# Loading pair 0's x first, splitting its query and value products, and a constant column in the second hypergraph product

## The chip, the cores and the metric

The kernel runs on all 8 cores of one Trainium2 chip. Each core works on 8 of the 64 graphs and exchanges nothing with the others. The time is that of the slowest core in device microseconds: median 106.15 us of three runs (105.44 to 106.23).

## The reference

Each of the 64 graphs has 128 nodes with 256 features and a 128 x 128 adjacency. Four residual layers follow each other, each on h = relu(layernorm(x)):

- Layer 0: q, k, v are projections of h; w is a scaled row sum of q * (adj @ (k * mask)), times the node mask; x gains softmax(w) * v, the softmax running over the nodes of a graph.
- Layer 1: attention weights adj * exp(query . key), divided by their row sums, average the values.
- Layer 2: weights exp(leaky(8 tanh((s_i + s_j) / 8))) * adj, normalised by rows and scaled by the row sums of adj, average y = h @ w.
- Layer 3: two hypergraph convolutions with the 0/1 incidence of adj, 256 to 512 and 512 to 256 wide, with relu and a layernorm over the 512 between them, plus the residual.

## The kernel before, in words

A core's eight graphs are four pairs, g = 0 to 3. Each engine follows an order of steps written out by hand (`ORDER`, L22 to L73); a step `name.g` works on pair g, and an `a` or `b` in it names one graph of the pair. Engines meet through semaphores only, and each engine takes its steps strictly in order, so whatever stands behind a waiting instruction waits too. The precise products are split: a float32 matrix is kept as a high and a low part, and each product is three matmuls per 128 rows of contraction (`split_product`, L875).

SyncE (SP) issues all input loads in the order of `"sync"` (L24) and then the stores (L288 to L297). Steps that matter here: `wqk0` (512 KB of layer-0 weights), `x_a` and `x_b` (128 KB each), `x.g` (256 KB), `adjT.g` (128 KB), `cols` (12 KB of bias columns and the mask by columns, L267), `mask_rows` (4 KB: the mask of both graphs of each pair, 2 rows of 2 KB, L275), `wv0`, `wv1`, `w2` (256 KB each), `w31`, `w32`, `adj` (512 KB each), `rows` (384 KB written, broadcast).

Layer 0 by steps. TensorE: `m0` multiplies the two weight halves (L930), `turn0` transposes H, `gather0` is adm @ H with adm = adjT * mask * rstd (L382 on GpSimd, which waits for `cols`), `project0_a/b` makes 512 columns, the query factor and the value, in one go (L994), `turn_w` turns the two score columns into rows, `turn_soft` turns the softmax back. VectorE: `w0_a/b` (L744) reduces the query part against the gathered keys; `wrow` (L751) multiplies the turned scores by `mask_rows` and takes their maximum, and waits for that load (L750); `prow` (L758) finishes the softmax; `x1` (L768) adds to x; `lo0` (L642) makes the low part of the turned H, without which `project0` can't start. ScalarE: `norm0`, `hi0`, `gathered0`, and `exp0` (L536), which waits for `wrow`.

Layer 3's end. `second_b/a` (L912) is the 512-wide product with 258 columns: 256 of the result, column 256 holding row sums, column 257 filled with zeros (L519). `turn_sq` transposes the sum of squares; `var_h` (L653 to L665) makes the variance in four small operations after that product; then come `rstd_h` on GpSimd, `z` (L671), `scatter` on TensorE, `out` (L676) and the store.

Of the kernel before, what the change touches and what calls it, by code (L numbers as in the profile page):

```python
# [7 lines left out]
ALU = mybir.AluOpType  # L8
# [20 lines left out]
        project0_b.2 project0_a.3 turn_w.2 turn1.0 gram.1 project0_b.3 mix1.0 turn_soft.2 turn_w.3 values1a.0  # L29
        turn1.1 scores1.0 values1b.0 mix1.1 turn_soft.3 values1a.1 average1.0 values1b.1 turn1.2 gram.2  # L30
        scores1.1 bw2 mix1.2 average1.1 turn2.0 values1b.2 values1a.2 turn1.3 scores1.2 hidden2.0 gram.3
        average1.2 turn_s.0 turn2.1 mix1.3 values1a.3 average2.0 values1b.3 scores1.3 turn2.2 hidden2.1
        turn_D.0 average1.3 turn_s.1 hidden2.2 gather.0 turn_s.2 average2.1 turn2.3 first_0.0 first_1.0
        turn_D.1 hidden2.3 average2.2 turn_s.3 second_b.0 gather.1 second_a.0 turn_D.2 average2.3 first_1.1
# [21 lines left out]
        norm0.0 hi_m0 hi0.0 hi_wv0 gathered0.0 norm0.1 hi_m1 hi0.1 gathered0.1 norm0.2 norm0.3 exp0.0 hi0.2  # L56
        hi_wv1 hi_w2 gathered0.2 exp0.1 hi0.3 gathered0.3 norm1.0 gram_out.0 hi1.0 exp0.2 hi_w31 norm1.1 u1.0
        gram_out.1 hi1.1 exp0.3 exp1.0 v1.0 u1.1 norm1.2 hi1.2 gram_out.2 exp1.1 v1.1 norm2.0 u1.2 norm1.3
        hi2.0 hi_w32 hi1.3 exp1.2 v1.2 norm2.1 gram_out.3 tanh2.0 y2.0 exp2.0 hi2.1 u1.3 norm2.2 exp1.3 v1.3
        hi2.2 norm3.0 scaleR.0 tanh2.1 y2.1 exp2.1 scaleH.0 hi3.0 norm2.3 tanh2.2 y2.2 hi2.3 exp2.2 relu_0.0  # L60
        hi_h_0.0 relu_1.0 hi_h_1.0 scaleR.1 norm3.1 tanh2.3 square_1.0 square_0.0 exp2.3 y2.3 hi3.1 scaleH.1
        norm3.2 scaleR.2 scaleH.2 relu_1.1 hi3.2 hi_h_1.1 relu_0.1 hi_h_0.1 norm3.3 scaleR.3 square_1.1
        square_0.1 relu_1.2 hi3.3 hi_h_0.2 relu_0.2 hi_h_1.2 square_0.2 square_1.2 relu_0.3 hi_h_0.3 relu_1.3
# [21 lines left out]
def build(nc, x, adj_in, adjT_in, cols_in, mask_rows_in, wqk0_in, wv0_in, wqk1_in, wv1_in, w2_in, w31_in, w32_in,  # L85
# [8 lines left out]
    with ExitStack() as ctx:  # L94
# [32 lines left out]
        m1_bank = [flat(3 - c, B, D + 1) for c in range(C)]  # L127
# [7 lines left out]
        wqk0 = raw[0][:, :].rearrange("p (w c d) -> p w c d", w=2, c=C)  # L135
# [22 lines left out]
        def parts(name, shape):  # L158
# [47 lines left out]
        s_wqk0, s_wqk1, s_wv0, s_wv1, s_w2, s_w31, s_w32, s_cols, s_rows, s_adj, s_mrows = (  # L206
            sem(f"s_{n}_loaded") for n in ("wqk0", "wqk1", "wv0", "wv1", "w2", "w31", "w32", "cols", "rows",
# [27 lines left out]
                                    "soft_mm", "soft_out"))  # L235
        s_tv0_mm, s_w0 = ([sem(f"s_{n}_{b}") for b in range(PAIR)] for n in ("tv0_mm", "w0_made"))
# [19 lines left out]
        def _(sp):  # L256
            for step, g in program("sync"):
# [10 lines left out]
                if step == "wqk0":  # L268
                    sp.dma_start(raw[0][:, :], wqk0_in).then_inc(s_wqk0, 16)  # L269
# [154 lines left out]
        def _(act):  # L424
# [180 lines left out]
        def _(dve):  # L605
# [258 lines left out]
        def _(pe):  # L864
# [64 lines left out]
            for step, g in program("tensor"):  # L929
                if step == "m0":  # L930
                    pe.wait_ge(s_wqk0, 16)
                    for c in range(C):
                        last = product(halves(3, A)[:, c, :],
                                       [(wqk0[:, 0, a, chunk(c)], wqk0[:, 1, a, :]) for a in range(C)])
                    last.then_inc(s_m0_mm, 1)
# [194 lines left out]
```

## Time and profile before

| quantity | value |
|---|---|
| median of three runs | 106.15 us |
| the profiled execution's own time | 105.0 us |
| its span, slowest core (core 4) | 103.2 us |
| spans of the 8 cores | 102.0 to 103.2 us |
| busy: TensorE, VectorE, ScalarE, GpSimd | 93%, 80%, 70%, 67% |
| HBM read, written per core | 5.39 MB, 1.05 MB |

The page shows one execution on its slowest core. The time of a run counts some work around the span of the instructions: here 105.0 against 103.2 us. Times in rows are microseconds from the start of the span.

### The profile page before, as it was taken

To read this page: it belongs to the slowest core of one execution; us is meant where nothing else is said; L and a number is where in the kernel's file an instruction comes from. 1 tells how busy PE (TensorE), PEld (TensorE's weight loads), DVE (VectorE), ACT (ScalarE), POOL (GpSimd) and SP (SyncE) were. 2 spreads that over 40 slices of the span, in tenths; PEclk is the share of its full clock that TensorE was granted. 3 is DMA by queue.
4 is the path that set the end of the run, shared out by engine and by line. 5 is a ranking of instruction groups with operands and counts; after the bars stand their busy time and mean duration, and the time that the engine had idled before them with its cause. 6 is when DMAs were issued, how large, how long until landed. Compare 5 with 4: busy or idle time off the path is not lost.

```text
span 103.2 us, 2270 instructions; the slowest of 8 cores (102.0 to 103.2 us)
## 1 busy us (share of the span) xinstructions
PE 95.9 (93%) x656; PEld 87.0 (84%) x656; DVE 82.1 (80%) x393; ACT 72.0 (70%) x181; POOL 68.7 (67%) x91
## 2 busy tenths in 40 slices
PE   6986699999999999999999998999999999999960
PEld 6965488778788999999999986997999999999920
DVE  0052597899989989999999899988978957789990
ACT  4025285677549875799995999999989999991000
POOL 4011676587979999799948744550689596779810
PEclk9999999999999999999999999999999999999999
DMA  3999999610000000000000000000000000002025
GB/s 56 260 212 277 338 385 321 192 56 2 0 0 3 0 3 6 3 0 0 0 0 6 0 0 0 0 0 10 0 0 3 0 0 0 6 0 102 0 105 203
DMA packets 3728, 6.58 MB, mean 64 GB/s; under 512 B 514, under 2 KB 2050, under 8 KB 3716
## 3 DMA queue, kind: packets, MB, share of 16 engines
q1 hardware_dynamic: 3716, 6.44, 20.3%
q8 instruction: 5, 0.08, 0.4%
q14 instruction: 7, 0.06, 0.3%
HBM read 5.39 MB, written 1.05 MB: 62 GB/s over the span
## 4 chain that ended last, share of the span: by engine, by line
PE 79%; DMA 8%; DVE 4%; SPq 2%; issue 2%; ACT 1%; POOL 1%; DVEq 0%; ACTq 0%; POOLq 0%
PE psum L872 71%; PE psum L868 8%; DMA cols<-in_cols_dram 8%; DVE XA L676 1%; ACT H L445 1%; DVE H L671 1%; DVE hidden_lo L650 1%; POOL adm L382 1%; PE psum L1006 1%; SPq L265 0%; SPq L271 0%; SPq L263 0%; SPq L261 0%; SPq L269 0%; DVEq L94 0%
## 5 line engine op out<-in xcount | busy, mean ns | idle before, releaser
L323 POOL TENSOR_TENSOR rstd<-var,minus_half 128x2 f32<-128x2 f32 x16 | 11.5, 717 | 13.8 <-DVE var L623 13.7
L642 DVE TENSOR_TENSOR hT_lo<-psum,hT_hi 128x512 fp32r<-128x512 f32 x16 | 10.9, 679 | 1.3 <-ACT hT_hi L594 0.7
L445 ACT ACTIVATE H<-XA,nmr 128x256 f32<-128x256 f32 x16 | 7.3, 506 | 5.5 <-DVE nmr L629 5.3
L455 ACT ACTIVATE hT_hi<-psum 128x512 fp32r<-128x512 f32 x12 | 7.1, 593 | 4.4 <-PE psum L868 4.4
L872 PE MATMUL psum<-pw_lo,hidden_hi 128*128 128x258 f32 x32 | 9.7, 302 | 0.2 <-DVE hidden_lo L650 0.2
L872 PE MATMUL psum<-hT_lo,pw_hi 128*128 128x256 f32 x32 | 9.5, 296 | 0.0
L872 PE MATMUL psum<-pw_hi,hidden_lo 128*128 128x258 f32 x32 | 9.0, 283 | 0.0
L872 PE MATMUL psum<-pw_hi,hidden_hi 128*128 128x258 f32 x32 | 9.0, 282 | 0.0
L872 PE MATMUL psum<-hT_hi,pw_lo 128*128 128x256 f32 x32 | 9.0, 280 | 0.0
L872 PE MATMUL psum<-hT_hi,pw_hi 128*128 128x256 f32 x32 | 8.9, 279 | 0.0
L416 POOL TENSOR_TENSOR xb<-XB,rows 128x512 f32<-128x512 f32 x4 | 5.4, 1342 | 5.3 <-DVE XB L843 5.3
L872 PE MATMUL psum<-vy,eb 128*128 128x257 f32 x32 | 8.3, 380 | 0.0
L868 PE MATMUL psum<-ident,H 128*128 128x128 f32 x48 | 7.1, 275 | 1.1 <-ACT H L445 1.1
L868 PEld LDWEIGHTS psum<-ident,H 128*128 128x128 f32 x48 | 5.5, 141 | 2.3 <-issue 1.1
L474 ACT ACTIVATE raw<-psum,cols 128x256 f32<-128x256 f32 x16 | 6.7, 475 | 0.7 <-PE psum L872 0.3
L872 PE MATMUL psum<-mv_lo,hT_hi 128*128 128x512 f32 x16 | 6.9, 433 | 0.0
L485 ACT ACTIVATE hidden_hi<-psum,cols 128x256 fp32r<-128x256 f32 x16 | 6.8, 487 | 0.0
L650 DVE TENSOR_TENSOR hidden_lo<-raw,hidden_hi 128x512 fp32r<-128x512 f32 x8 | 5.7, 732 | 1.2 <-ACT raw L474 0.8
L397 POOL TENSOR_TENSOR squares<-squares 128x512 f32<-128x512 f32 x4 | 5.2, 1291 | 2.1 <-ACT squares L493 2.1
L420 POOL TENSOR_TENSOR xb<-xb,XA 128x512 f32<-128x512 f32 x4 | 5.1, 1280 | 2.2 <-ACT XA L450 2.2
L872 PEld LDWEIGHTS psum<-pw_lo,hidden_hi 128*128 128x128 f32 x32 | 6.0, 189 | 0.5 <-issue 0.4
L872 PE MATMUL psum<-mv_hi,hT_hi 128*128 128x512 f32 x16 | 6.3, 393 | 0.0
(170 smaller groups left out, 361.0 us busy)
## 6 DMA issues: line engine op xcount, KB each, us to landing
raw<-in_w_dram SPq DMA_DIRECT2D x2, 512.0 KB, 10.4
XA<-in_x_dram SPq DMA_DIRECT2D x3, 256.0 KB, 8.2
out_dram<-XA SPq DMA_DIRECT2D x3, 256.0 KB, 2.2
raw<-in_wqk_dram SPq DMA_DIRECT2D x1, 513.0 KB, 7.0
raw<-in_wqk_dram SPq DMA_DIRECT2D x1, 512.0 KB, 4.3
adjT<-in_adjT_dram SPq DMA_DIRECT2D x4, 128.0 KB, 8.2
wv<-in_wv_dram SPq DMA_DIRECT2D x2, 256.0 KB, 8.5
adj<-in_adj_dram SPq DMA_DIRECT2D x1, 512.0 KB, 11.8
```

Of the source, the lines that this page charges most:

```text
L323: gp.tensor_tensor(rstd[g][:, :], var[g][:, :], minus_half[:, :], ALU.pow).then_inc(s_ln[g], 1)
L397: gp.tensor_tensor(sq[:, 0:2, :, :], sq[:, 0:2, :, :], sq[:, 2:4, :, :], ALU.add).then_inc(s_sqsum, 1)
L416: gp.tensor_tensor(xb[g][:, :, :], XB[g][:, :, :], wide(b2_bc), ALU.add).then_inc(s_xb, 1)
L420: gp.tensor_tensor(xb[g][:, :, :], xb[g][:, :, :], XA[g][:, :, :], ALU.add).then_inc(s_xbh, 1)
L445: last = sc.activation(H[g][:, b, :], X[l][g][:, b, :], ACT.Relu, bias=nmr[g][:, b:b + 1])
L455: sc.activation(hT_hi[g][:, :, :, :], quarters(g, A), ACT.Copy).then_inc(s_hi[l], 1)
L474: last = sc.activation(hidden[g][:, k, :, :], src[:, i, :, :], ACT.Relu, bias=b1_col[:, k:k + 1])
L485: last = sc.activation(hidden_hi[g % 2][:, k, :, :], src[:, i, :, :], ACT.Relu, bias=b1_col[:, k:k + 1])
L642: v.tensor_tensor(hT_lo[g][:, :, :, :].rearrange("p c b n -> p (c b n)"), flat(g, A), hT_hi[g][:, :, :, :].bitcast(F32).rearrange("p c b n ...
L650: v.tensor_tensor(hidden_lo[g % 2][:, half, :, :], hidden[g][:, half, :, :], hidden_hi[g % 2][:, half, :, :].bitcast(F32), ALU.subtract).t ...
L868: return nc.tensor.transpose(dst, src, ident[:, :])
L872: last = mm(dst, a, b, start=(i == 0), stop=(i == len(terms) - 1))
```

## The change

- Loads: `x_a x_b` go first, `wqk0` is cut into two loads of 256 KB that follow, each with a semaphore of its own; the later loads stand in another order. `mask_rows` goes from ninth of 20 to nineteenth of 21.
- `m0` is cut into `m0_a` and `m0_b`, each behind its half of the weights, accumulating in another bank; `m1` moves to other banks, and `turn0.2` waits until they are read.
- For pair 0 `project0` becomes `query0` (256 columns, doesn't need `wv0`) and `value0` (256 columns, behind `w0` and, for b, behind `wrow.0`). `x1` waits for it.
- Column 257 of the second product is filled with -1/512^2 in place of 0, so that the product itself gives the scaled row sum; the scaling operation L658 goes. The mean of squares is a step of its own, `mean_sq`; the last pair's turned squares lie in pair 0's bank, and so its `mean_sq` need not wait for the second product, while `turn_sq.3` waits for pair 0's outputs.
- All five orders are written anew.

```diff
     "sync": """
-        wqk0 x_a x_b wqk1 adjT.0 cols wv0 x.1 mask_rows x.2 adjT.1 x.3 w2 rows adjT.2 wv1 adjT.3 w31 w32 adj
+        x_a x_b wqk0_a wqk0_b wqk1 adjT.0 cols x.1 adjT.1 adjT.3 x.2 wv0 x.3 adjT.2 w32 wv1 rows adj mask_rows
+        w2 w31
...
-        m0 turn0.0 m1 gather0.0 vecs project0_a.0 turn0.1 gather0.1 project0_b.0 project0_a.1 turn_w.0 turn0.2
-        turn0.3 project0_b.1 turn_soft.0 gather0.2 turn_w.1 gather0.3 gram.0 project0_a.2 turn_soft.1
...
+        m0_a m0_b turn0.0 m1 gather0.0 vecs query0_a query0_b turn0.1 gather0.1 turn_w.0 value0_a turn0.2
+        value0_b project0_a.1 turn_soft.0 project0_b.1 gather0.2 turn_w.1 turn0.3 gather0.3 project0_a.2
...
-        stats0.0 aggr0.0 neg0.0 eps0.0 has.0 lo_m0 binv.0 lo0.0 stats0.1 aggr0.1 eps0.1 neg0.1 stats0.2 has.1
-        binv.1 aggr0.2 lo_m1 neg0.2 lo0.1 stats0.3 w0_a.0 aggr0.3 eps0.2 neg0.3 w0_b.0 out_vecs eps0.3 w0_a.1
-        wrow.0 wa prow.0 lo0.2 soft.0 w0_b.1 x1.0 wrow.1 stats1.0 aggr1.0 eps1.0 prow.1 lo0.3 has.2 soft.1
...
+        stats0.0 aggr0.0 eps0.0 neg0.0 lo_m0 lo0.0 has.0 binv.0 stats0.1 has.1 aggr0.1 eps0.1 neg0.1 stats0.2
+        aggr0.2 binv.1 w0_a.0 neg0.2 eps0.2 w0_b.0 lo_m1 out_vecs wrow.0 lo0.1 stats0.3 prow.0 aggr0.3 lo0.2
+        eps0.3 w0_a.1 soft.0 neg0.3 x1.0 w0_b.1 stats1.0 wrow.1 aggr1.0 eps1.0 wa prow.1 lo0.3 soft.1 shift1.0
...
-        norm0.0 hi_m0 hi0.0 hi_wv0 gathered0.0 norm0.1 hi_m1 hi0.1 gathered0.1 norm0.2 norm0.3 exp0.0 hi0.2
+        norm0.0 hi_m0 hi0.0 gathered0.0 norm0.1 hi_wv0 hi_m1 norm0.2 hi0.1 gathered0.1 exp0.0 hi0.2 hi_wv1
...
-                    sc.activation(w32_p[0][:, :, D + 1], ones[:, 0:K], ACT.Copy, scale=0.0)
+                    sc.activation(w32_p[0][:, :, D + 1], ones[:, 0:K], ACT.Copy, scale=-1.0 / (DH * DH))
...
+            def hidden_mean_square(b, g):
+                if g < NG - 1:
+                    dve.wait_ge(s_z_mm[b], g + 1)
+                dve.wait_ge(s_sq_mm, g + 1)
+                v.tensor_scalar(hT[g][:, 0, b, :], turned_squares(g, b), 1.0 / DH, 0.0, ALU.mult, ALU.add,
+                                accum_out=mean_square[g][:, b:b + 1]).then_inc(s_lnh[g][b], 1)
...
-                v.tensor_scalar(minus_scaled, own(g, b, D, 1), -1.0 / (DH * DH), None, ALU.mult)
...
+                    if step == f"query0_{'ab'[b]}":
+                        ready("m0")
+                        pe.wait_ge(s_lo[0], 1)
+                        pe.wait_ge(s_g0, 1)
+                        project(own(0, b, 0, D), 0, b, m0_p).then_inc(s_tv0_mm[b], 1)
+                    if step == f"value0_{'ab'[b]}":
+                        ready("wv0")
+                        pe.wait_ge(s_w0[b], 1)
+                        if b == 1:
+                            pe.wait_ge(s_wrow, 1)
+                        project(own(0, b, D, D), 0, b, wv0_p).then_inc(s_v0_mm, 1)
```

## Rows read from the trace of the kernel before

**Rows 1.** The page: busy us, share, instructions; GB/s in 40 slices of 2.58 us.
```profile
PE 95.9 (93%) x656; PEld 87.0 (84%) x656; DVE 82.1 (80%) x393; ACT 72.0 (70%) x181; POOL 68.7 (67%) x91
...
GB/s 56 260 212 277 338 385 321 192 56 2 0 0 3 0 3 6 3 0 0 0 0 6 0 0 0 0 0 10 0 0 3 0 0 0 6 0 102 0 105 203
```
**Rows 2.** Windows, core 4: length, then busy us (instructions) by engine.
```profile
20.00:25.00 5.00, 5.00 (x30) 4.05 (x30) 4.88 (x27) 3.23 (x11) 4.24 (x7) 1.00 0.15 46
...
85.00:90.00 5.00, 5.00 (x44) 4.97 (x42) 3.66 (x12) 4.79 (x13) 3.48 (x4) 1.00 0.02 3
```
**Rows 3.** Waits of TensorE, core 4: us in total, times, longest.
```profile
PE psum L868 <- ACT H L445: 1.1, 2, 0.7
...
PE psum L872 <- POOL adm L382: 1.0, 1, 1.0
```
**Rows 4.** Chain that ended last, core 4: start us, us, what.
```profile
3.06 7.92 DMA cols<-in_cols_dram
...
11.38 0.62 POOL adm L382
...
12.13 2.11 PE psum L872 x14
...
14.26 1.64 PE psum L872 x6
15.89 0.44 PE psum L868 x4
16.33 3.63 PE psum L872 x16
...
26.78 2.95 PE psum L872 x12
...
57.33 1.46 PE psum L872 x12
```
**Rows 5.** DMA issues, the mask's row: count, KB (no landing told).
```profile
mask_rows<-in_mask_rows_dram SPq DMA_DIRECT2D x1, 4.0 KB
```
**Rows 6.** Timeline, core 4: steps of the slots that move (start us, us).
```profile
17.00 0.69 DVE L642 TENSOR_TENSOR hT_lo<-psum,hT_hi 128x512 fp32r<-128x512 f32 x1 [0.53 <-ACT hT_hi L455]
...
20.49 0.27 DVE L751 CUSTOM_DVE_ANT_0 wrow<-psum,mask_rows 2x128 f32<-2x128 f32 x1
```
**Rows 7.** Loads w31 (L287) and w32 (L285) on core 4: issue, us to landing.
```profile
L287 SPq DMA_DIRECT2D raw<-in_w_dram x1: 556/556/556, 10.7 to 10.7; - x1
DMA to landing us min/median/max: 9.4/9.4/9.4
...
L285 SPq DMA_DIRECT2D raw<-in_w_dram x1: 572/572/572, 11.3 to 11.3; - x1
DMA to landing us min/median/max: 11.3/11.3/11.3
```
**Rows 8.** The same two loads on core 2, and its first project0 matmul.
```profile
L287 SPq DMA_DIRECT2D raw<-in_w_dram x1: 520/520/520, 11.5 to 11.5; - x1
DMA to landing us min/median/max: 10.5/10.5/10.5
...
L285 SPq DMA_DIRECT2D raw<-in_w_dram x1: 632/632/632, 12.1 to 12.1; - x1
DMA to landing us min/median/max: 11.2/11.2/11.2
...
14.20 0.47 PE L872 MATMUL psum<-mv_lo,hT_hi 128*128 128x512 f32 x1
```
**Rows 9.** Timeline, core 4: the last pair's variance and outputs.
```profile
96.92 0.16 DVE L658 TENSOR_SCALAR mv<-psum 128x1 f32<-128x1 f32 x1
96.99 0.28 DVE L659 TENSOR_SCALAR_CACHE_REDUCE hT<-psum 128x128 f32<-128x128 f32 x1
...
97.32 0.22 DVE L662 SCALAR_TENSOR_TENSOR var<-psum,mv,mean_square 128x1 f32<-128x1 f32 x1
...
99.09 1.40 DVE L676 TENSOR_TENSOR XA<-psum,xb 128x256 f32<-128x256 f32 x4
```

More of the change, by code:

```diff
@@ L30 @@
[L30 to L34, printed above, removed]
@@ new lines @@
+        turn_soft.1 project0_b.2 project0_a.3 turn1.0 turn_w.2 gram.0 project0_b.3 gram.1 turn_soft.2 mix1.0
+        turn_w.3 turn1.1 values1a.0 values1b.0 scores1.0 turn_soft.3 mix1.1 values1a.1 average1.0 values1b.1
+        gram.2 turn1.2 scores1.1 bw2 mix1.2 average1.1 turn2.0 turn1.3 values1a.2 values1b.2 scores1.2
+        hidden2.0 gram.3 average1.2 turn_s.0 turn2.1 mix1.3 values1a.3 average2.0 values1b.3 scores1.3 turn2.2
+        turn_D.0 hidden2.1 average1.3 turn_s.1 gather.0 hidden2.2 average2.1 turn_s.2 turn2.3 first_0.0
@@ L38 @@
+        first_1.0 hidden2.3 turn_D.1 average2.2 turn_s.3 second_b.0 gather.1 second_a.0 turn_D.2 average2.3
+        first_1.1 gather.2 first_0.1 turn_sq.0 turn_D.3 first_0.2 first_1.2 second_b.1 gather.3 turn_sq.1
+        second_a.1 first_0.3 first_1.3 second_a.2 scatter_a.0 scatter_b.0 turn_sq.2 second_b.2 scatter_a.1
+        second_a.3 turn_sq.3 second_b.3 scatter_b.1 scatter_b.2 scatter_a.2 scatter_a.3 scatter_b.3
     """,
     "vector": """
-        stats0.0 aggr0.0 neg0.0 eps0.0 has.0 lo_m0 binv.0 lo0.0 stats0.1 aggr0.1 eps0.1 neg0.1 stats0.2 has.1
@@ new lines @@
+        x1.1 w0_a.2 stats1.1 w0_b.2 aggr1.1 w0_a.3 eps1.1 wrow.2 lo1.0 prow.2 has.2 shift1.1 w0_b.3 soft.2
+        has.3 x1.2 wrow.3 binv.2 binv.3 lo1.1 prow.3 stats1.2 soft.3 aggr1.2 eps1.2 p1.0 x1.3 shift1.2
+        stats1.3 x2.0 aggr1.3 eps1.3 stats2.0 lo1.2 shift1.3 aggr2.0 neg2.0 p1.1 eps2.0 out_bw2 x2.1 deg.0
+        lo2.0 stats2.1 aggr2.1 lo1.3 p1.2 neg2.1 s2.0 asum x2.2 leaky.0 stats2.2 a2.0 aggr2.2 eps2.1 neg2.2
+        lo2.1 x3.0 stats3.0 aggr3.0 p1.3 eps3.0 neg3.0 eps2.2 s2.1 scaleG.0 lo2.2 x2.3 leaky.1 stats2.3 a2.1
@@ L55 @@
     "scalar": """
-        norm0.0 hi_m0 hi0.0 hi_wv0 gathered0.0 norm0.1 hi_m1 hi0.1 gathered0.1 norm0.2 norm0.3 exp0.0 hi0.2
[L57 to L63, printed above, removed]
+        norm0.0 hi_m0 hi0.0 gathered0.0 norm0.1 hi_wv0 hi_m1 norm0.2 hi0.1 gathered0.1 exp0.0 hi0.2 hi_wv1
+        norm0.3 gathered0.2 hi0.3 exp0.1 gathered0.3 norm1.0 hi1.0 exp0.2 gram_out.0 hi_w31 norm1.1 u1.0 hi1.1
+        exp0.3 gram_out.1 hi_w2 exp1.0 v1.0 u1.1 norm1.2 gram_out.2 hi1.2 exp1.1 v1.1 norm2.0 norm1.3 u1.2
+        hi2.0 hi1.3 hi_w32 exp1.2 v1.2 norm2.1 gram_out.3 tanh2.0 y2.0 exp2.0 hi2.1 u1.3 norm2.2 exp1.3 v1.3
+        hi2.2 norm3.0 scaleR.0 tanh2.1 y2.1 exp2.1 hi3.0 scaleH.0 norm2.3 tanh2.2 y2.2 hi2.3 exp2.2 relu_0.0
+        hi_h_0.0 relu_1.0 hi_h_1.0 norm3.1 scaleR.1 tanh2.3 square_1.0 square_0.0 exp2.3 y2.3 hi3.1 scaleH.1
+        norm3.2 scaleR.2 scaleH.2 relu_1.1 hi3.2 square_1.1 hi_h_1.1 relu_0.1 hi_h_0.1 square_0.1 norm3.3
+        scaleR.3 relu_0.2 hi_h_0.2 hi3.3 square_0.2 relu_1.2 hi_h_1.2 square_1.2 relu_0.3 hi_h_0.3 relu_1.3
         hi_h_1.3 square_1.3 square_0.3 scaleH.3
@@ L124, in own, with turned_squares @@
             return flat(g, (B if b == 0 else A) + first, n)
-        m1_bank = [flat(3 - c, B, D + 1) for c in range(C)]
+        def turned_squares(g, b):
+            return own(0 if g == NG - 1 else g, b, D + 4, P)
+        m1_bank = [flat(2, (A, B)[c], D + 1) for c in range(C)]
         vecs_bank = flat(2, B)[:, D + 2:D + 2 + C + 1]
@@ L134, in build @@
         raw = [sb(f"raw_{g}", [P, 1024 + (C if g == 1 else 0)]) for g in range(NG)]
-        wqk0 = raw[0][:, :].rearrange("p (w c d) -> p w c d", w=2, c=C)
+        wqk0 = raw[0][:, :].rearrange("p (c w d) -> p c w d", w=2, c=C)
         wqb1 = raw[1][:, 0:C * (D + 1)].rearrange("p (c d) -> p c d", c=C)
@@ L205, in build @@
         s_adjT = [sem(f"s_adjT_loaded_{g}") for g in range(NG)]
-        s_wqk0, s_wqk1, s_wv0, s_wv1, s_w2, s_w31, s_w32, s_cols, s_rows, s_adj, s_mrows = (
-            sem(f"s_{n}_loaded") for n in ("wqk0", "wqk1", "wv0", "wv1", "w2", "w31", "w32", "cols", "rows",
+        s_wqk0 = [sem(f"s_wqk0_loaded_{a}") for a in range(C)]
+        s_wqk1, s_wv0, s_wv1, s_w2, s_w31, s_w32, s_cols, s_rows, s_adj, s_mrows = (
+            sem(f"s_{n}_loaded") for n in ("wqk1", "wv0", "wv1", "w2", "w31", "w32", "cols", "rows",
                                            "adj", "mask_rows"))
@@ L267, in _ @@
                     sp.dma_start(cols[:, :], cols_in).then_inc(s_cols, 16)
-                if step == "wqk0":
-                    sp.dma_start(raw[0][:, :], wqk0_in).then_inc(s_wqk0, 16)
+                if step == "wqk0_a":
+                    sp.dma_start(raw[0][:, 0:2 * D], wqk0_in[0]).then_inc(s_wqk0[0], 16)
+                if step == "wqk0_b":
+                    sp.dma_start(raw[0][:, 2 * D:4 * D], wqk0_in[1]).then_inc(s_wqk0[1], 16)
                 if step == "wqk1":
@@ L496, in _ @@
                 if step == "hi_m0":
-                    high("m0", halves(3, A), s_m0_mm, 1)
+                    high("m0", both(3, 0, D), s_m0_mm, 1)
                 if step == "hi_m1":
@@ L651, in hidden_low @@
                                 hidden_hi[g % 2][:, half, :, :].bitcast(F32), ALU.subtract).then_inc(s_hid_lo[h], 1)
+            def hidden_mean_square(b, g):
[4 more added lines that the diff above has]
+                                accum_out=mean_square[g][:, b:b + 1]).then_inc(s_lnh[g][b], 1)
             def hidden_variance(b, g):
-                minus_scaled = mv[g][:, b, 1:2]
                 dve.wait_ge(s_z_mm[b], g + 1)
-                dve.wait_ge(s_sq_mm, g + 1)
-                v.tensor_scalar(minus_scaled, own(g, b, D, 1), -1.0 / (DH * DH), None, ALU.mult)
-                v.tensor_scalar(hT[g][:, 0, b, :], own(g, b, DV + 2, P), 1.0 / DH, 0.0, ALU.mult, ALU.add,
-                                accum_out=mean_square[g][:, b:b + 1]).then_inc(s_lnh[g][b], 1)
                 dve.wait_ge(s_lnh[g][b], 1)
-                v.scalar_tensor_tensor(var[g][:, b:b + 1], own(g, b, D, 1), minus_scaled, mean_square[g][:, b:b + 1],
+                v.scalar_tensor_tensor(var[g][:, b:b + 1], own(g, b, D, 1), own(g, b, D + 1, 1), mean_square[g][:, b:b + 1],
                                        ALU.mult, ALU.add).then_inc(s_lnh[g][b], 1)
@@ L680, in _ @@
                     dve.wait_ge(s_hi_of["m0"], 1)
-                    v.tensor_tensor(m0_p[1][:, :, :], halves(3, A), m0_p[0][:, :, :].bitcast(F32), ALU.subtract
+                    v.tensor_tensor(m0_p[1][:, :, :], both(3, 0, D), m0_p[0][:, :, :].bitcast(F32), ALU.subtract
                                     ).then_inc(s_lo_of["m0"], 1)
@@ L851, in _ @@
                 for b in range(PAIR):
+                    if step == f"mean_sq_{'ab'[b]}":
+                        hidden_mean_square(b, g)
                     if step == f"var_h_{'ab'[b]}":
@@ L929, in _ @@
             for step, g in program("tensor"):
[L930 to L935, printed above, removed]
+                for a in range(C):
+                    if step == f"m0_{'ab'[a]}":
+                        pe.wait_ge(s_wqk0[a], 16)
+                        for c in range(C):
+                            last = mm(both(3, 0, D)[:, c, :], wqk0[:, a, 0, chunk(c)], wqk0[:, a, 1, :],
+                                      start=(a == 0), stop=(a == C - 1))
+                        if a == C - 1:
+                            last.then_inc(s_m0_mm, 1)
                 if step == "m1":
@@ L966, in _ @@
                         pe.wait_ge(s_hid_lo[h], g + 1)
+                    if g == NG - 1:
+                        pe.wait_ge(s_out[0], 1)
+                        pe.wait_ge(s_out[1], 1)
                     for b in range(PAIR):
-                        last = turn(own(g, b, DV + 2, P), squares[g % 2][:, 0, b, :])
+                        last = turn(turned_squares(g, b), squares[g % 2][:, 0, b, :])
                     last.then_inc(s_sq_mm, 1)
@@ L979, in _ @@
                     pe.wait_ge(s_h[0], g + 1)
+                    if g == 2:
+                        pe.wait_ge(s_lo_of["m1"], 1)
+                        pe.wait_ge(s_vecs, 1)
                     if g == 3:
@@ L1096 @@
     shared = {
-        "wqk0": np.concatenate([chunks(wqk[:, :D].T), chunks(wqk[:, D:].T)], axis=1).reshape(P, -1),
+        "wqk0": np.stack([chunks(wqk[:, :D].T), chunks(wqk[:, D:].T)], axis=2).transpose(1, 0, 2, 3).reshape(2, P, -1),
         "wv0": chunks(L0_gnn_Wv),
```

35 lines of the change are left out of this document (16 added, 19 removed).

## The prediction

> **What bounds the kernel now.** I read the busy shares first: TensorE is busy 93% of the span, VectorE 80% [rows 1]. A mean says little, so the windows come next: from 20 to 25 us TensorE is busy 5.00 of 5.00 us and VectorE 4.88, from 85 to 90 us TensorE is again busy throughout and VectorE 3.66 [rows 2]. The reader is to see that there is a long stretch in which every microsecond that TensorE loses is lost for good, and that at its beginning VectorE has no room either. The waits of TensorE confirm it: its two longest entries are 1.1 us for ScalarE's H and 1.0 us for the first adm [rows 3].
>
> The chain of waits tells when this stretch begins. The 12 KB of cols are issued at 3.06 us and land 7.92 us later, at 10.98; adm follows at 11.38, and TensorE runs from 12.13 on without a break worth naming; the first project0 starts at 14.26 [rows 4]. A load of 12 KB that takes 7.92 us isn't slow by its size: it stands behind the 1.44 MB issued ahead of it (wqk0, x_a, x_b, wqk1, adjT.0). So where a load stands in SyncE's order sets when it lands, however small it is. That is the row on which the forecast rests.
>
> So TensorE's end is: start of the first gather, plus its work, plus what it waits for in between, plus the tail of the last pair.
>
> **The front.** With x_a and x_b first, the statistics and H come earlier, by up to the 512 KB that no longer stand ahead. But the first gather waits for cols, and ahead of cols stand the same loads as before, 1.44 MB in another order. SyncE issues one load more before cols (wqk0 is two), which moves cols' issue by some 0.4 us, while cols waits in the queue for 7.92 us anyway [rows 4]. I take 0 for the front. The bounds: the two smaller loads may move faster or slower than one large; plus or minus 0.5 us.
>
> The cut of m0 into halves has the same 8 matmuls and lies before 12.13 us, where TensorE waits anyway: 0. The banks that m1 now uses make turn0.2 wait for lo_m1 and out_vecs on VectorE; these stand directly ahead of wrow.0, and TensorE comes to turn0.2 after turn_w.0, which needs the steps just before them; a few tenths at most, swallowed by the wait below.
>
> **Splitting project0 for pair 0.** Before: 12 matmuls of 512 columns. A run of 12 such took 2.95 us; a run of 12 with 258 columns took 1.46 us [rows 4]. So 24 narrow ones cost 2.92 us: no difference, minus 0.03. What the split gives is order: the scores of pair 0 are there after 1.46 us instead of after both graphs' 2.95, and value0 no longer needs wv0 early. wv0's landing moves back behind x.1, adjT.1, adjT.3 and x.2, 768 KB; at 338 to 385 GB/s in those slices [rows 1] that is 2.0 to 2.3 us, and value0_a is 2.7 us later than project0_a was. Covered, with little over.
>
> **mask_rows.** This is the step with a price. It is 4 KB; its row has no landing [rows 5]. It was the ninth load, with 1.98 MB ahead of it. It becomes the nineteenth of 21, with only w2 and w31 (0.79 MB) behind. Ahead of it stand, of the 5.39 MB that a core reads, 4.60 MB.
>
> When would 4.60 MB have landed? Two ways from the trace. The GB/s row, multiplied by slices of 2.58 us, gives 3.94 MB after six slices (15.5 us) and 0.83 MB in the seventh [rows 1]; 4.60 MB have moved at 15.5 + 2.58 x 0.66 / 0.83 = 17.6 us. That is a mean over the DMA engines and knows nothing of a late one: the lower end. The other way is by loads. In the old order w31 ends at 4.34 MB and w32 at 4.87 MB, so 4.60 MB lies halfway between. On core 4 w31 landed at 10.7 + 9.4 = 20.1 and w32 at 11.3 + 11.3 = 22.6 [rows 7]: halfway 21.3 us. On core 2 it is 11.5 + 10.5 = 22.0 and 12.1 + 11.2 = 23.3 [rows 8]: halfway 22.6. These are landings of the last share, so they are the upper end: 17.6 to 22.6 us.
>
> When is it wanted? wrow.0 waits for it (L750). TensorE reaches turn_w.0 at 14.26 plus query0 1.46, turn0.1 0.44 and gather0.1. The gather is 0.68: the run of 16 took 3.63 us [rows 4], of which 12 are the wide 2.95. That makes 16.8; turn_w.0 is one transpose, a quarter of 0.44. So wrow.0 could run at about 17.5 us, once lo_m1 and out_vecs ahead of it are done. TensorE goes on with value0_a (half of 1.46) and turn0.2 (0.44), and stands at **18.1 us** before value0_b, which the diff makes wait for wrow.0. On VectorE lo0.1, stats0.3 and everything after stand behind wrow.0; on ScalarE exp0.0 waits for it, with hi0.2 and norm0.3 behind. project0_a.1, TensorE's next, needs lo0.1. So nothing is left that could run in the gap.
>
> In the old order wrow.0 ran at 20.49 and lo0.1 at 17.00, three microseconds ahead of it [rows 6]; the old order never showed when mask_rows lands because everything else was later.
>
> The loss: landing + 0.27 for wrow [rows 6] - 18.1. On core 4 with its upper landing 3.5 us, on core 2 (first project0 at 14.20 [rows 8], hence 18.05) 4.8 us; with the lower landing 0. I take a landing of 22.0 us for the core that ends last: the time is that of the slowest of eight cores, each with its own late engines, so the upper end is nearer. That is 4.2 us. After it VectorE has lo0.1 (0.69) while TensorE does value0_b (0.73): covered. But VectorE then has stats0.3, prow.0, lo0.2, w0_a.1 and x1.0 to deliver at a time when it was full before (4.88 of 5 [rows 2]); I add 0.3, bounds 0 to 1.0.
>
> A rule bears on the landing. The Trainium skill ("DMA: Bandwidth & Descriptors", section on why a DMA increments its semaphore by 16) has a transfer spread over the largest number of engines, up to 16, that divides its slowest dimension, here two for two rows; another section of that page (queues, rings and completion order) says that such a load's completion tells nothing of the other engines of an earlier load. By that rule mask_rows needs two engines' queues to be drained, not all sixteen, and may land anywhere between my two ends. No row here shows its landing.
>
> **The tail.** For the last pair the scaling (0.16) and the mean of squares (0.28 and its read) go from behind the second product: var begins at 97.32, and the scaling at 96.92 [rows 9]; 0.40 us gained, bounds 0 to 0.6, as the four outputs that follow (1.40 us) keep VectorE busy. The seven other scalings save 1.1 us of VectorE where TensorE is full [rows 2]: 0. The constant instead of zero costs nothing, the product has 258 columns already. turn_sq.3 now waits for pair 0's outputs; they lie several steps ahead in both orders; 0 if they stay there.
>
> **The middle.** The new orders move single steps past neighbours. The waits that they could remove are those of [rows 3], 1.1 us in all; as much could be added. I take 0, bounds -0.8 and +0.8.
>
> **Sum.** 4.2 + 0.3 - 0.03 - 0.4 = +4.1 us. Against the profiled execution: span 103.2 + 4.1 = 107.3, and with the 1.8 us around it 109.1, where it had 105.0. That execution was 1.1% faster than the median 106.15, on which +4.1 gives 110.2. I forecast **109.7 us**, between the two.
>
> **Rivals.**
>
> *The mask is in time* (no wait). For: the lower landing, 17.6 us, is about the 17.5 at which wrow.0 is ready; by the rule above only two engines count. Against: cols [rows 4], small too, got no better treatment, and the slowest of eight cores decides. The point that decides is a landing before 17.8 us on every core (18.1 less wrow's 0.27). Then the tail's 0.4 is left and the middle's up to 0.8: 105.0 to 105.8 us. Chance 0.17, of which 0.08 is over 1% faster.
>
> *Half the wait.* The two rows come with engines that are ahead, landing at 18.5 to 20.5 on the last core. A loss of 0.7 to 2.7, plus 0.3, less 0.4: 106.7 to 108.7 us. Chance 0.22.
>
> *The front gives something.* cols lands sooner, with smaller loads ahead, and TensorE starts 0.5 us earlier. While the mask holds TensorE up this changes nothing, for the landing is an absolute time; alone it would make 105.2 us. Chance 0.03, faster by half.
>
> The forecast (full wait, 3 us and more) has the rest, 0.58.
>
> **How the numbers follow.** What a measurement here can tell from no change is about 1%, 1.06 us. Slower by more: 0.58, and nearly all of the half wait, 0.20: 0.78. Faster by more: 0.08 and 0.01: 0.09. Within: 0.13. The range: above, a landing at w32's own on core 2 (23.3) with VectorE's 1.0 gives 5.5 + 1.0 - 0.4 on the median, 112.2; below it must reach through the half wait and the edge of the first rival: 106.0 to 112.0. The forecast's own range is 108.5 to 112.0.
>
> **What would show it.** Right: wrow (L751) on VectorE and value0_b on TensorE begin with a wait of some microseconds that a DMA of mask_rows ends, near 21 to 22.5 us, and from there TensorE is as full as before; the scaling L658 is gone. The tail is right if var follows second_b.3 directly. Wrong: mask_rows ends no wait, or wrow.0 runs before 18 us; or TensorE recovers the loss later through gaps that I don't see; or the gather of pair 0 starts clearly before 12 us.

## The result

The changed kernel takes 112.48 us (median of four runs, 111.32 to 112.89), the kernel before 105.80 beside it: 1.062 times as long, interval 1.051 to 1.073. The direction was forecast; the size was not. 109.7 us was forecast with a range to 112.0, so the time lies outside it. Ratios compare fast runs alone; the profiled execution counts as a slow one, but at 112.42 us it lies among the others, and of their 32 cores 31 show a mean granted clock of 0.984 or less, as its own late cores do.

### The profile after

The page of the profiled execution (112.42 us), core 7, first the busy time, then the 40 slices of 2.77 us, then the chain that ended last.

```profile
span 110.6 us, 2298 instructions; the slowest of 8 cores (104.0 to 110.6 us)
...
PE 99.9 (90%) x668; PEld 90.3 (82%) x668; DVE 81.1 (73%) x385; ACT 71.8 (65%) x181; POOL 68.7 (62%) x91
...
PE   6879997039999999999999998999999999999990
...
DVE  0502993045589898989999998999998970879891
...
PEclk9999999965699999999999999999999999999999
...
PE 67%; SPq 10%; DMA 9%; DVE 8%; issue 3%; ACT 0%; DVEq 0%
PE psum L888 61%; DMA mask_rows<-in_mask_rows_dram 9%; PE psum L884 5%; SPq L274 3%; SPq L268 2%; DVE hidden_lo L661 1%; DVE hT_lo L653 1%; DVE XB L857 1%; SPq L290 1%; SPq L294 1%; SPq L288 1%; DVE stats L621 1%; PE psum L1043 1%; SPq L284 1%; DVE XA L689 0%
```

The reader is to see two holes, one above the other. In the eighth slice (19.4 to 22.1 us) TensorE and VectorE are both empty, and the chain names the cause, 9% of the span for a load of 4 KB. Just behind it PEclk (the granted clock of TensorE, in tenths) falls to 5 and 6. In the page of the kernel before it didn't do so anywhere:

```profile
PEclk9999999999999999999999999999999999999999
```

TensorE's busy time is 99.9 us, where it was 95.9 [rows 1]: nearly the same work took longer.

The waits of core 7 (us in total, times, longest), and its chain (start us, us):

```profile
DVE wrow L764 <- DMA mask_rows<-in_mask_rows_dram: 5.9, 1, 5.9
ACT erow L547 <- DVE nmax L768: 5.6, 1, 5.6
PE psum L888 <- DVE wmax L764: 5.2, 1, 5.2
```

```profile
12.36 0.73 SPq L294
13.09 0.04 issue
13.13 9.83 DMA mask_rows<-in_mask_rows_dram
22.96 0.03 issue
22.99 0.02 DVEq L763
23.01 0.49 issue
23.51 0.28 DVE wrow L764
23.79 0.02 DVE wmax L764
23.81 0.14 issue
23.94 4.18 PE psum L888 x12
```

mask_rows is issued at 13.13 us and lands at 22.96. Three engines wait for it: VectorE 5.9 us, ScalarE's exp0.0 5.6 us, TensorE's value0_b 5.2 us. In the kernel before no engine waits for this load on any core. The landing isn't the end of it either: wrow starts 0.55 us after it, value0_b another 0.43 us later.

Then the clock. The windows of core 7 (length; busy us and instructions of TensorE, its weight loads, VectorE, ScalarE, GpSimd; granted clock; DMA) and TensorE's timeline:

```profile
18.70:23.90 5.20, 0.04 (x1) 0.00 (x0) 0.36 (x3) 0.00 (x0) 1.68 (x5) 0.92 0.88 222
...
25.00:26.00 1.00, 1.00 (x5) 0.90 (x5) 0.96 (x8) 0.51 (x1) 0.00 (x0) 0.50 0.08 33
...
30.00:31.00 1.00, 1.00 (x6) 0.85 (x5) 0.33 (x1) 0.00 (x0) 0.00 (x0) 1.00 0.00 0
```

```profile
18.14 0.60 PE L884 MATMUL psum<-ident,H 128*128 128x128 f32 x4
23.94 0.55 PE L888 MATMUL psum<-mv_lo,hT_hi 128*128 128x256 f32 x1 [5.20 <-DVE wmax L764]
...
25.36 0.63 PE L888 MATMUL psum<-mv_lo,hT_hi 128*128 128x512 f32 x1
25.79 0.63 PE L888 MATMUL psum<-mv_hi,hT_lo 128*128 128x512 f32 x1
...
30.00 0.40 PE L888 MATMUL psum<-mv_hi,hT_lo 128*128 128x512 f32 x1
30.23 0.39 PE L888 MATMUL psum<-mv_hi,hT_hi 128*128 128x512 f32 x1
```

In the gap, at 23.0 us, TensorE's granted clock falls to 0.50, 1.2 GHz, and it stays there until close to 30 us. Its matmuls of 512 columns start 0.43 us apart (25.36, 25.79), and 0.23 us apart at 30.00 and 30.23, when the clock is back. So the gap is paid twice: once as idle time, once as slow work behind it. The Trainium skill ("TensorE: Matmul & The Clock Gate", part 1) says that the idle array is throttled to half rate and that activity releases it; this trace agrees: the clock fell at 23.0 us, in the idle stretch, and was back at 29.9, with TensorE busy since 23.94.

Cores whose wait was short kept the clock (the mean is over the whole span; the 0.003 that core 1 lacks lie at its last outputs):

```profile
core 1: 104.5 us, clock 0.997
...
core 3: 104.0 us, clock 1.000
...
core 6: 110.4 us, clock 0.969
core 7: 110.6 us, clock 0.969
```

The start of value0_b on each core shows what the clock costs (us; e1, e3 and e5 are experiments told below):

| kernel, core | TensorE's wait | mean clock | value0_b starts | span | span less start |
|---|---|---|---|---|---|
| changed, 3 | 1.3 | 1.000 | 19.58 | 103.97 | 84.4 |
| changed, 1 | 1.6 | 0.997 | 20.21 | 104.47 | 84.3 |
| changed, 0 | 5.2 | 0.982 | 22.97 | 108.46 | 85.5 |
| changed, 6 | 6.1 | 0.969 | 23.51 | 110.41 | 86.9 |
| changed, 7 | 5.2 | 0.969 | 23.94 | 110.63 | 86.7 |
| e1, 0 | none | 1.000 | 17.31 | 101.65 | 84.3 |
| e3, 1 | 3.2 | 0.969 | 22.60 | 109.45 | 86.9 |
| e5, 1 | 1.3 | 1.000 | 22.99 | 107.28 | 84.3 |
| e5, 3 | 1.8 | 0.984 | 23.13 | 109.03 | 85.9 |

Whatever is behind value0_b takes 84.0 to 84.6 us on every core of the changed kernel, e1 and e3 to e6 that kept the clock there, with a gap ahead of it or without. (On one core each of e7 and e8 it took 85.4 and 85.6 us at full clock, with a wait of 1.1 us for another step of VectorE in it.) Where the clock was halved it took 1.2 to 2.6 us more. The length of the wait doesn't set this price: cores 0 and 7 both waited 5.2 us, but core 0 had its clock back at 26 us, after 3.1 us of work, and paid 1.2 us; core 7 had it back after 5.9 us of work and paid 2.4. Their windows, core 0 first:

```profile
26.00:30.00 4.00, 4.00 (x21) 3.03 (x21) 2.90 (x17) 1.57 (x4) 2.48 (x4) 1.00 0.01 4
26.00:30.00 4.00, 4.00 (x11) 2.71 (x10) 1.95 (x10) 0.91 (x2) 2.75 (x4) 0.52 0.02 4
```

### The profile page after: what moved, and what is told of

Same layout as the page of the kernel before. It is cut to its first block, busy times and chain, and to the rows that moved or that the text cites. A ratio compares the mean times of both kernels' runs of the same rounds, so it can differ in the third digit from the quotient of the medians.

```text
span 110.6 us, 2298 instructions; the slowest of 8 cores (104.0 to 110.6 us)
## 1 busy us (share of the span) xinstructions
PE 99.9 (90%) x668; PEld 90.3 (82%) x668; DVE 81.1 (73%) x385; ACT 71.8 (65%) x181; POOL 68.7 (62%) x91
## 4 chain that ended last, share of the span: by engine, by line
PE 67%; SPq 10%; DMA 9%; DVE 8%; issue 3%; ACT 0%; DVEq 0%
PE psum L888 61%; DMA mask_rows<-in_mask_rows_dram 9%; PE psum L884 5%; SPq L274 3%; SPq L268 2%; DVE hidden_lo L661 1%; DVE hT_lo L653 1%; DVE XB L857 1%; SPq L290 1%; SPq L294 1%; SPq L288 1%; DVE stats L621 1%; PE psum L1043 1%; SPq L284 1%; DVE XA L689 0%
## 5 line engine op out<-in xcount | busy, mean ns | idle before, releaser
L334 POOL TENSOR_TENSOR rstd<-var,minus_half 128x2 f32<-128x2 f32 x16 | 11.5, 721 | 24.7 <-DVE var L634 24.7
L888 PE MATMUL psum<-mv_lo,hT_hi 128*128 128x512 f32 (+1 forms) x20 | 8.9, 444 | 5.2 <-DVE wmax L764 5.2
L653 DVE TENSOR_TENSOR hT_lo<-psum,hT_hi 128x512 fp32r<-128x512 f32 x16 | 10.8, 678 | 3.1 <-ACT hT_hi L605 2.9
L888 PEld LDWEIGHTS psum<-mv_lo,hT_hi 128*128 128x128 f32 x20 | 4.5, 226 | 6.3 <-issue 5.4
L888 PE MATMUL psum<-mv_hi,hT_lo 128*128 128x512 f32 (+1 forms) x20 | 7.9, 397 | 0.0
L888 PE MATMUL psum<-mv_hi,hT_hi 128*128 128x512 f32 (+1 forms) x20 | 7.9, 396 | 0.0
```

Source lines behind the costliest of these rows:

```text
L334: gp.tensor_tensor(rstd[g][:, :], var[g][:, :], minus_half[:, :], ALU.pow).then_inc(s_ln[g], 1)
L653: v.tensor_tensor(hT_lo[g][:, :, :, :].rearrange("p c b n -> p (c b n)"), flat(g, A), hT_hi[g][:, :, :, :].bitcast(F32).rearrange("p c b n ...
L888: last = mm(dst, a, b, start=(i == 0), stop=(i == len(terms) - 1))
```

## The experiments

The theory: mask_rows' landing makes the whole loss, by the wait and by the clock behind it. The rivals: the new orders or the loads in halves lose time by themselves; the wait alone makes the loss and the clock is covered; a load of 4 KB doesn't matter.

### e1: mask_rows early

```diff
-        x_a x_b wqk0_a wqk0_b wqk1 adjT.0 cols x.1 adjT.1 adjT.3 x.2 wv0 x.3 adjT.2 w32 wv1 rows adj mask_rows
+        x_a x_b wqk0_a wqk0_b wqk1 adjT.0 cols mask_rows x.1 adjT.1 adjT.3 x.2 wv0 x.3 adjT.2 w32 wv1 rows adj
         w2 w31
```

> The changed kernel with one edit: the 4 KB load of mask_rows stands directly behind cols, eighth of 21, as little is ahead of it as in the kernel before; all else as changed. Theory A (the landing of mask_rows holds up wrow.0 and value0_b; all that is lost hangs on it, the halved TensorE clock after the gap included): the gap of about 5 us on TensorE is gone, the granted clock is 1.0 throughout, and the time is 104.6 to 105.8 us, ratio 0.985 to 1.000 to the kernel before. Rival B (the new orders, the loads in halves or the split products lose time by themselves, the mask's wait lies over it): the gap is gone but the time stays at 108 us or more, ratio above 1.02.

Measured: 104.76 us, the kernel before 104.89 beside it; ratio 1.001, interval 0.997 to 1.005. Windows of core 0 and VectorE's wrow there:

```profile
15.00:20.00 5.00, 5.00 (x33) 4.24 (x32) 4.71 (x28) 3.77 (x10) 4.21 (x9) 1.00 0.97 277
20.00:25.00 5.00, 5.00 (x26) 3.89 (x25) 4.56 (x27) 3.31 (x9) 3.92 (x6) 1.00 0.30 108
```

```profile
16.45 0.28 DVE L764 CUSTOM_DVE_ANT_0 wrow<-psum,mask_rows 2x128 f32<-2x128 f32 x1
```

TensorE is full where it was empty, wrow runs at 16.45 us on this core and at 15.9 to 17.8 on all eight. One word moved in one line takes back the whole loss. All other parts together neither gain nor lose anything that can be measured: theory A; rival B falls. One part of the expectation missed: core 2 has half the clock from 8.3 to 11.7 us, ahead of all this; e8 takes that up.

### e2: mask_rows late in the kernel before

```diff
-        wqk0 x_a x_b wqk1 adjT.0 cols wv0 x.1 mask_rows x.2 adjT.1 x.3 w2 rows adjT.2 wv1 adjT.3 w31 w32 adj
+        wqk0 x_a x_b wqk1 adjT.0 cols wv0 x.1 x.2 adjT.1 x.3 w2 rows adjT.2 wv1 adjT.3 w31 mask_rows w32 adj
```

> The kernel before with one edit: mask_rows moves from ninth place to between w31 and w32, 4.34 MB ahead of it. Theory A: the load lands near 20 to 22 us; here wrow.0 was ready at 20.5 and lo0.1 stands ahead of it, so the wait is 0 to 2 us on the slowest core, too short to halve the clock, and the time rises by 0.3 to 2 us (106.1 to 107.8). Rival B: a load of 4 KB doesn't matter, time as before within 0.5 us.

Measured: 105.94 us, ratio 1.008, interval 1.005 to 1.011, which is 0.5 to 1.2 us more than the kernel before. The load landed at 17.0 to 21.6 us, by core. On core 4, the last to end:

```profile
17.58 0.69 DVE L642 TENSOR_TENSOR hT_lo<-psum,hT_hi 128x512 fp32r<-128x512 f32 x1
...
21.69 0.28 DVE L751 CUSTOM_DVE_ANT_0 wrow<-psum,mask_rows 2x128 f32<-2x128 f32 x1 [0.23 <-DMA mask_rows<-in_mask_rows_dram]
```

lo0.1 runs 4 us ahead of the waiting wrow, so that TensorE has project0_a.1 to do, and wrow itself is wanted later, at 21.5 us here against 17.6 on core 7 of the changed kernel: VectorE waits only 0.23 us. On cores 6 and 7 the wait (0.95 and 0.89 us on VectorE) reaches TensorE as 1.1 and 1.0 us ahead of turn_soft.0. On core 4 no wait of TensorE goes back to the mask, and its chain runs over a load of x, so how much of the 0.8% is the mask's isn't shown. The load is late here too, at 17.0 to 21.6 us against 18.6 to 23.0 in the changed kernel, and the time rises by 0.8% against 6.2%; there everything stands behind it.

### e4: mask_rows two places earlier

```diff
-        x_a x_b wqk0_a wqk0_b wqk1 adjT.0 cols x.1 adjT.1 adjT.3 x.2 wv0 x.3 adjT.2 w32 wv1 rows adj mask_rows
+        x_a x_b wqk0_a wqk0_b wqk1 adjT.0 cols x.1 adjT.1 adjT.3 x.2 wv0 x.3 adjT.2 w32 wv1 mask_rows rows adj
```

> The changed kernel with mask_rows two places earlier, ahead of rows and adj (3.68 MB ahead of it, not 4.60). Theory A, by doses: it lands at 17.5 to 19.7 us, the gap on TensorE is 0 to 1.7 us, no half clock, and the time lies 0 to 1.7 us above e1: 105.0 to 107.0. Rival B: as the changed kernel within 1 us, 111.3 to 112.9.

Measured: 105.42 us, ratio 1.005, interval 1.002 to 1.009. It landed at 16.4 to 17.9 us; the longest wait of TensorE, on core 5:

```profile
PE psum L888 <- DVE wmax L764: 1.2, 1, 1.2
```

No core shows half the clock ahead of its last outputs. So the doses are in order: behind 3.7 MB the ratio is 0.4 points above e1's, which the intervals don't set apart, behind 4.6 MB 6.1 points. The two loads between, 0.9 MB, moved the landing by 1.2 to 5.5 us, by core, and raised the longest wait of TensorE from 1.2 to 6.1 us. In all, the 4 KB landed at 8.7 to 10.6 us in e1 (1.4 MB ahead, issued at 4.0), at 16.4 to 17.9 here (issued at 9.8 to 10.8) and at 18.6 to 23.0 in the changed kernel (issued at 11.0 to 13.1).

### e3 and e5: the gap filled

Ahead of value0_b of pair 0, 8 products of ones (e3), then 16 (e5), into a bank that nobody reads then; the rest as changed.

```diff
                     if step == f"value0_{'ab'[b]}":
+                        if b == 1:
+                            for _ in range(16):
+                                mm(flat(3, B)[:, 0:P], ones[:, :], ones[:, :], start=True, stop=True)
                         ready("wv0")
```

> The changed kernel with one addition: 8 matmuls of ones by ones (128 x 128, float32, 0.47 us each at full clock, 3.7 us in all) into an unused bank, directly ahead of value0_b.0, so that TensorE is idle for 1 to 1.5 us instead of 5 while mask_rows is awaited. Theory A with two parts (the wait itself about 4 to 5 us, and the half clock after it about 2 to 2.5 us): the clock stays at 1.0, wrow.0 still runs at its landing, and the time falls by 2 to 2.5 us to 109.5 to 110.5. Rival C (the wait alone makes the loss; the half clock lies beside other waits of VectorE and costs nothing): 112 to 112.5, as the changed kernel.

Measured: 111.63 us, ratio 1.063, interval 1.057 to 1.068. A miss: the expected 2 us didn't come. The 8 products took 1.95 us, half of what was reckoned: their pace had been taken from the start of the kernel, where the windows show a clock of 1.00 too, but the clock records begin only at 3.8 us or later in these traces, so that this 1.00 is not measured. 1.6 to 3.2 us of gap were left, and five of the eight cores still show a mean clock of 0.985 or less. They end 85.9 to 86.9 us after value0_b begins; cores 0, 4 and 6 kept the clock there and end 84.5 to 84.6 us after it.

> The changed kernel with 16 matmuls of ones ahead of value0_b.0 in place of the 8 of the run before. Those 8 took 1.95 us in the gap, half of what was reckoned from their pace at the start of the kernel, and left 1.7 to 3.2 us idle; the clock still halved on most cores. 16 take 3.9 us and leave at most 1.5 us. Theory A with two parts (wait, and half clock after it): no core shows a granted clock under 0.99, the span of each core is its landing of mask_rows plus 85.4 us (as on the cores of all runs so far that kept the clock), some 107.5 to 108.5 us on the slowest, and the time is 109 to 110.3 us. Rival C (the half clock costs nothing beside other waits): 111.5 to 112.5 us.

Measured: 109.87 us, ratio 1.047, interval 1.042 to 1.053. The cores:

```profile
core 0: 106.8 us, clock 1.000
core 1: 107.3 us, clock 1.000
...
core 3: 109.0 us, clock 0.984
core 4: 107.5 us, clock 1.000
```

The wait for mask_rows was still there: it landed at 22.0 us on core 1, whose span is 107.3; value0_b started at 22.99, and 84.3 us later it ended. The clock fell on core 3 alone, which had 1.8 us left to wait, and that core ended last, 1.6 us later than its landing (22.14) would have had it. That one core misses the expectations of 0.99 and, with 109.0 us, of the slowest span; the time doesn't miss its own. Between the changed kernel's ratio and this one lie 1.5 points, 1.5 us, a quarter of the loss, but their intervals overlap a little (from 1.051 there, up to 1.053 here; e3's, from 1.057, lies clear above), and in the profiled executions the last landing came 0.3 us earlier here (22.64 against 22.96). What makes rival C fall is the comparison of cores: with the clock kept the rest takes 84.0 to 84.6 us, with it halved 85.9 (core 3).

### e6: cols first

Against e1; the first pair of lines goes on unchanged, the second too.

```diff
-        x_a x_b wqk0_a wqk0_b wqk1 adjT.0 cols mask_rows x.1 adjT.1
+        x_a x_b cols wqk0_a wqk0_b adjT.0 wqk1 mask_rows x.1 adjT.1
...
-        m0_a m0_b turn0.0 m1 gather0.0 vecs query0_a query0_b turn0.1
+        m0_a m0_b turn0.0 gather0.0 m1 query0_a query0_b vecs turn0.1
```

> The kernel e1 (mask_rows behind the early loads) with cols moved to third place, behind x_b, adjT.0 ahead of wqk1, gather0.0 ahead of m1 on TensorE, and vecs behind query0_b. Theory D (with the mask out of the way the front is set by the landing of cols, behind which the first gather stands in all kernels so far at 10.5 to 12.7 us): the gather starts at 8.5 to 10 us, query0 1 to 2 us earlier than in e1, and the time falls by 0.5 to 1.5 us to 103.3 to 104.3, ratio 0.985 to 0.995. Rival E (the front is set by the loads as a whole, wqk1 and x.1 come no earlier, and what TensorE wins it waits for a few steps on): as e1 within 0.4 us, 104.4 to 105.2.

Measured: 105.22 us, ratio 1.004, interval 1.001 to 1.007. The chain of the core that ended last:

```profile
2.58 5.27 DMA raw<-in_wqk_dram
7.89 1.93 PE psum L950 x4
9.82 0.85 PE psum L884 x4
10.67 5.49 PE psum L888 x34
```

The first gather began at 8.7 to 10.5 us in place of 10.5 to 12.7, and query0 1.2 us earlier than in e1 on the mean of the cores, but vecs now lies behind query0 and costs there what it had cost ahead: value0_b begins at 17.1 to 18.7 us, in e1 at 17.0 to 18.7. On this core the front now hangs on the second half of wqk0, which landed at 7.85, and on half the clock that it has from 8.1 to 11.5 us; on others the chain begins at adjT.0 (cores 1 and 6) or at wv0 (3, 4 and 5). Rival E: one load earlier isn't the front earlier.

### e7: the weights first again

Against e1; the lines go on unchanged.

```diff
-        x_a x_b wqk0_a wqk0_b wqk1 adjT.0 cols mask_rows x.1 adjT.1
+        wqk0_a wqk0_b x_a x_b wqk1 adjT.0 cols mask_rows x.1 adjT.1
```

> The kernel e1 with the two halves of wqk0 ahead of x_a and x_b, as in the kernel before. What it undoes is the loading of x first. Theory F (x first gives nothing, for the first gather waits for cols, behind the same bytes either way): as e1 within 0.3 us. Rival G (x first gives a few tenths because m0, turn0 and m1 no longer crowd before the gather, or costs some because m0 comes later): 0.5 us or more above, or below, e1.

Measured: ratio 1.000, interval 0.996 to 1.004, where e1 has 1.001. Loading x first gives nothing and costs nothing that shows within 0.4%: theory F.

### e8: TensorE kept busy at the start

Against e1.

```diff
-WARM_UPS = 9
+WARM_UPS = 14
...
                         if a == C - 1:
                             last.then_inc(s_m0_mm, 1)
+                        else:
+                            for _ in range(4):
+                                mm(flat(1, B)[:, 0:P], ones[:, :], ones[:, :], start=True, stop=True)
```

> The kernel e1 with TensorE kept busy at the start: 14 warm-up products in place of 9, and 4 more between m0_a and m0_b, where it waited for the second half of the weights. In e1 one core (core 2) showed half the clock from 8.3 to 11.7 us after idle stretches of 1.1 and 0.5 us; its m1 took 2.67 us, against 1.9 us on a core at full clock, its first gather began last (12.7 us), and it ended last. Theory H (the half clock, which priced the gap of the changed kernel, also sets the last core of e1): no core shows half clock before 14 us, the slowest span is 102.3 to 102.7 us and the time 0.2 to 0.6 us under e1's, ratio to the kernel before 0.993 to 0.999. Rival E (the loads set the front whatever the clock): as e1, ratio 0.999 to 1.004.

Measured: 104.91 us, ratio 1.000, interval 0.998 to 1.003. In e1 core 2 had shown the clock's price at the front:

```profile
10.17 2.67 PE L888 MATMUL psum<-raw 128*128 128x257 f32 x8
12.68 1.02 PE L888 MATMUL psum<-H,adm 128*128 128x256 f32 x4
```

In e8 no core has it before 14 us, and the time is the same: rival E. None of the versions beats the kernel before.

## Why the prediction was right or wrong

**What bounds the kernel: right.** The 4 KB load landed by its place in SyncE's order (e1, e4), and TensorE gets nothing back afterwards: value0_b's start plus 84.0 to 84.6 us is the span on all cores of the changed kernel, e1 and e3 to e6 that kept the clock behind it.

**The place of the wait: right.** wrow.0 was forecast to be ready at 17.5 us; VectorE began to wait at 17.6. value0_b, lo0.1 and exp0.0 stood still as named.

**The size of the wait: too small by a fifth.** Forecast 4.2 us, measured 5.2 on core 7, and 3.3 to 6.1 on the six cores that waited long. The landing of the last core was 22.96, not 22.0; it lies above even the 22.6 that the two loads of [rows 7, 8] gave as the upper end. From the landing to value0_b passed 0.98 us where only wrow's 0.27 was counted. Against this TensorE came to stand at 18.7, not 18.1. The lower end of 17.6 was far: the earliest core got its mask at 18.6 us.

**The step that failed: the sum has no term for the clock.** The wait was put into the sum as if TensorE resumed at its old pace. It is as full as before by busy time, as forecast, but it resumed at half the pace, and that is 2.4 us on core 7 (86.7 less 84.3). The time lies 0.5 us above the range and 0.3 above the 112.2 that the prediction works out for its upper end; this term alone, and the missing 1.0 us of the wait alone, is more than that. The windows of [rows 2] have a granted clock of 1.00 in both stretches, and the prediction doesn't speak of it; in the kernel before it is full until the last products, and a gap of 4 us, which that kernel never had there, was priced by idle time alone.

**VectorE's 0.3 us behind the wait: not there.** The 84.3 and 84.4 us of cores 1 and 3 behind the wait and the 84.3 of e1 without it leave nothing for it.

**The front: right, 0.** On core 7 query0 began at 14.25, in the kernel before on its slowest core at 14.26 [rows 4]; e7 undoes x first and the time stays. e6 went further than the prediction: even with cols out of the way the front stays where it is.

**The split of project0: right, 0**, as far as shown: e1 keeps it, together with all other parts.

**The tail: right in size, but paid for elsewhere.** VectorE, core 7:

```profile
105.11 0.22 DVE L675 SCALAR_TENSOR_TENSOR var<-psum,mean_square 128x1 f32<-128x1 f32 x1 [0.17 <-PE psum L888]
105.36 0.15 DVE L678 TENSOR_SCALAR var<-var 128x1 f32<-128x1 f32 x1
105.54 0.42 DVE L689 TENSOR_TENSOR XA<-psum,xb 128x256 f32<-128x256 f32 x1
```

The scaling and the mean of squares no longer stand between the last second product and var, as they did in [rows 9]. From the end of that product to the end of the last output it is 3.22 us, before 3.61: 0.39 gained against a forecast of 0.40. But the new order of TensorE puts one scatter more ahead of that product, 0.43 us by the trace, and so it ends later by as much.

**The middle: the forecast of 0 was off by 0.4 us to the good.** Past 35 us TensorE's idle time adds up to 0.56 us in e1 and 0.95 before, on each core. With the tail that makes what little e1 has on the kernel before: from the start of query0 (project0) to the last output 85.9 us on core 0 against 86.2; too little for the measurement.

**The sum, put right.** Core 7 against the slowest core before, both starting layer 0's products at the same time: 5.2 for the wait, 2.4 for the clock, -0.2 left over for all the rest, 7.4 us; spans 110.6 and 103.2. The medians moved by 6.7.

**The rivals.** The mask was in time, before 17.8 us, on no core. Half the wait happened on cores 1 and 3 (landings at 19.2 and 18.6, waits of 1.6 and 1.3 us), whose spans of 104.5 and 104.0 are close to the kernel before's, but not on the cores that set the time. The landings spread from 18.6 to 23.0 us over eight cores, and the slowest of them decides. The Trainium skill's rule on two rows and two engines ("DMA: Bandwidth & Descriptors", on the 16 increments) agrees: the trace has three updates of the mask's semaphore per core, one within 0.8 us of the issue and two at landings. Whether the same load cut into more rows would land sooner was not run.

## What to carry to other kernels

Here a small load was as late as the bytes ahead of it made it, and what it cost was set by when it was wanted and by what stood behind its wait: the time rose by 0.8% where other work stood ahead of the waiting step (e2, not all of it shown to be the mask's) and by 6.2% where none did. A gap of several microseconds on a full TensorE is to be priced at its length plus the slow work behind it; ask after the granted clock whenever a change makes the engine idle. Of an order made anew, look first at every load that moved backwards and at the first step that waits for it.

## What the runs showed of the hardware that was not expected

- How long TensorE had been idle did not always tell whether it kept its clock. Waits of 3.3 us and more halved it on all six other cores of the changed kernel, those of 1.2 to 1.6 us ahead of value0_b didn't (the changed kernel's cores 1 and 3, e4's core 5); but 1.8 us halved it on e3's core 5 and e5's core 3, where 2.5 us (e3's core 0) and 1.9 us (e5's core 7) didn't, and at the front of e1 core 2 was at 0.50 from 8.3 us on, after idle stretches of 1.1 and 0.5 us.
- The clock can fall after the work has resumed: on core 4 of the changed kernel (wait 3.3 us) it was 1.00 from the start of value0_b at 22.24 to 23.3 us and 0.50 from 23.5 to 26.7, with TensorE busy throughout.
- From the landing of mask_rows to the start of the VectorE step that waited for it passed 0.54 to 0.55 us on all cores of the changed kernel (22.96 to 23.51 on core 7), in e2 0.13 to 0.14 us (21.56 to 21.69 on core 4). The cause of the difference stays open.
- Products of ones, whose results nobody reads, lowered the time by some 1.5 us (e5), though on core 6 they themselves held value0_b up, to 21.32 us with the load landed at 19.09.
